# A block-diagonal second attention product and a new order of blocks in a 12-layer windowed-attention stack

**Trace summary.** One profiled execution on the slowest core, in us unless ns is written; L12 is line 12 of the kernel. 1 busy time (PEld: TensorE's weight loads), 2 busy tenths in 40 slices (PEclk: granted clock), 3 DMA queues, 4 the chain that ended last, 5 costly groups with the idle time before them and its releaser, 6 DMA issues. The chain is left out here.

```text
span 853.4 us, 37072 instructions; the slowest of 8 cores (839.5 to 853.4 us)
## 1 busy us (share of the span) xinstructions
PE 794.1 (93%) x14972; PEld 573.0 (67%) x14972; DVE 678.1 (79%) x1255; ACT 633.2 (74%) x1329; POOL 584.1 (68%) x947
## 2 busy tenths in 40 slices
PE   5799999999999999999888889999999999999977
PEld 2367777777778777777632347767766766666764
DVE  4799999999999999996462567777777888788843
ACT  4679899898898998898457266666677777667752
POOL 4998888888888888883120576666677777767720
PEclk9999999999999999999999778888899999999999
DMA  8743434434434434311080021133333333332110
GB/s 239 220 127 90 124 105 117 135 91 126 140 112 122 120 92 117 98 40 40 2 231 19 1 69 46 41 88 90 87 85 97 89 93 86 102 90 65 40 40 10
DMA packets 49338, 79.43 MB, mean 93 GB/s; under 512 B 8720, under 2 KB 15888, under 8 KB 49168
## 3 DMA queue, kind: packets, MB, share of 16 engines
q1 hardware_dynamic: 49168, 77.06, 32.5%
HBM read 34.37 MB, written 9.63 MB: 52 GB/s over the span
## 5 line engine op out<-in xcount | busy, mean ns | idle before, releaser
L1384 POOL TENSOR_TENSOR rot<-t 128x512 f32<-128x512 f32 x168 | 213.0, 1274 | 35.3 <-DVE t L1200 35.2
L1423 POOL TENSOR_TENSOR qkn<-rot,rn 128x512 f32<-128x512 f32 x168 | 173.2, 1042 | 2.1
L980 ACT ACTIVATE sq<-duo 128x512 f32<-128x512 f32 x168 | 100.1, 596 | 58.3 <-PE duo L657 57.5
L1199 DVE TENSOR_TENSOR t<-duo,table 128x512 f32<-128x512 f32 x168 | 114.8, 683 | 31.5 <-POOL table L257 13.7
L1200 DVE TENSOR_TENSOR t<-duo,table 128x512 f32<-128x512 f32 x168 | 114.1, 679 | 0.0
L655 PE MATMUL duo<-w_pair,in_hi 128*128 128x512 f16 x252 | 101.0, 401 | 11.1 <-DVE t L1200 10.1
L690 PE MATMUL duo<-ident,qkn 128*128 128x128 f32 x672 | 103.6, 286 | 4.6 <-ACT pT L1018 2.1
L1206 DVE TENSOR_REDUCE n<-sq 128x16 f32<-128x1024 f32 x84 | 101.7, 1211 | 7.0 <-ACT sq L980 7.0
L656 PE MATMUL duo<-w_pair,in_hi 128*128 128x512 f16 x252 | 100.8, 400 | 0.0
L657 PE MATMUL duo<-w_pair,in_lo 128*128 128x512 f16 x252 | 100.7, 400 | 0.0
L690 PEld LDWEIGHTS duo<-ident,qkn 128*128 128x128 f32 x672 | 77.3, 144 | 30.6 <-issue 8.8
(11 more groups left out here) (167 smaller groups left out, 1647.9 us busy)
## 6 DMA issues: line engine op xcount, KB each, us to landing
arena<-arena SPq DMA_DIRECT2D x168, 128.0 KB
arena<-arena SPq DMA_DIRECT2D x168, 64.0 KB
w_stage<-in_wqkv SPq DMA_DIRECT2D x36, 256.0 KB, 4.4
w_split<-w_pair SPq DMA_DIRECT2D x36, 256.0 KB, 2.5
w_pair<-w_split SPq DMA_DIRECT2D x36, 256.0 KB, 3.2
lw<-in_layer_w SPq DMA_DIRECT2D x24, 256.0 KB, 4.4
lw<-in_layer_w SPq DMA_DIRECT2D x24, 170.5 KB, 2.7
lw<-in_layer_w SPq DMA_DIRECT2D x12, 192.0 KB, 3.2
```

What stands on the lines that cost most here:

```text
L1199: dve.tensor_tensor(t1[:, b, :].rearrange("p (h d) -> p h d", d=DH), src, cos, ALU.mult)
L1384: pool.tensor_tensor(rot[:, c, :], t1[:, c % 2, :], t2[:, c % 2, :], ALU.add).then_inc(pool_add, 1)
L1423: pool.tensor_tensor(qkn[:, c, :].rearrange("p (h d) -> p h d", d=DH), rot[:, c, :].rearrange("p (h d) -> p h d", d=DH), rn[:, c, :].unsqu ...
```

**Starting point.**

| what | before |
|---|---|
| median of 3 runs | 846.77 us (846.12 to 848.34) |
| profiled execution | 855.18 us |
| its span, slowest core (core 6) | 853.4 us |
| spans of all cores | 839.5 to 853.4 us |
| granted clock, cores 0 to 5 / 6 and 7 | 0.986 to 0.992 / 0.955 and 0.954 |
| busy PE, DVE, ACT, POOL (core 6) | 794.1, 678.1, 633.2, 584.1 us |
| instructions | 37072, of them 14972 matmuls |
| instruction queues (q8, q14) | 119 and 51 packets, 1.95 and 0.42 MB |

**Computes.**

```python
def attn_layer(x, Wqkv, qs, ksc, Wo):           # 16 heads of 64, windows of 32
    q, k, v = split(x @ Wqkv)                   # rotary and l2 norm on q and k
    sim = einsum('bhwie,bhwje->bhwij', bq, bk2) * 8   # a window's 32 queries on 64 keys
    attn = softmax(mask(sim), -1)
    out = einsum('bhwij,bhwje->bhwie', attn, bv2)     # the second product
    return out.reshape(b, n, INNER) @ Wo
def ffn(x):                                     # 6 layers, DIM 128
    for i in range(6):
        x = attn_layer(shift_tokens(x), ...) + x
        x = ffn_layer(shift_tokens(x), ...) + x  # layernorm, W1, gelu gate, W2
    return x
x = x + 0.5 * ffn(layernorm(x))                 # stack 0, 512 tokens
x = x + attention(layernorm(x))                 # global, sigmoid scores
x = x + 0.5 * ffn(layernorm(x))                 # stack 1
```

**Patch.** The values are laid out so that one matmul takes two heads: `vw` has, for each window, a 128 x 128 block with one head's values in rows 0 to 63 and the other's in rows 64 to 127, beside each other, and zeros elsewhere. A matmul then has 128 rows of weights, 32 queries and 128 moving columns, and a tile has 32 of them. The two windows that were read in place are copied too, 10 DMAs in a tile for 8. The zeros are written once, at the start. `pe_pv` is counted twice in a tile, so `scale_out` and `store_prob` wait for one half. To make room, the rotary table of stack 1 takes the place of that of stack 0 and is loaded in the global attention, and that stage's operands move from `arena` to `rot`; the rows of Wo are permuted on the host to match. On every engine both lists of blocks have a new order.

```diff
-V_DMAS = 2 * WPT
-IN_PLACE = (1, 3)
+V_DMAS = 2 * (WPT + 1)
 NV = 2
...
-        n_vw = 2 * WPT * CH
+        n_vw = 2 * WPT * 2 * CH
         arena = sb("arena", [P, n_vw + NV * 2 * CH])
-        vw = arena[:, 0:n_vw].rearrange("p (a w c) -> p a w c", a=2, w=WPT)
+        vw = arena[:, 0:n_vw].rearrange("p (a w h c) -> p a w h c", a=2, w=WPT, h=2)
         vtok = arena[:, n_vw:].rearrange("p (s a c) -> p s a c", s=NV, a=2)
         smax = sb("smax", [P, 2, PAIRS])
...
+            def zero_others(engine, p):
+                for h in range(2):
+                    engine.memset(vw[h * KEYS:(h + 1) * KEYS, p, :, 1 - h, :], 0.0).then_inc(vw_zeroed[p], 1)
...
-                            sp.wait_ge(pe_pv, tile_done(T - 2))
+                            sp.wait_ge(pe_pv, tile_done(T - 2, 1, 2))
                         sp.wait_ge(act_v, tile_done(T, par, 2))
-                        sp.dma_start(vw[r:r + WIN, p, 0, :], vtok[P - WIN:P, (T - 1) % NV, par, :]).then_inc(v_loaded[p], 16)
-                        sp.dma_start(vw[r + WIN:r + KEYS, p, 0, :], vtok[0:WIN, T % NV, par, :]).then_inc(v_loaded[p], 16)
-                        for w in (w for w in range(1, WPT) if w != IN_PLACE[par]):
-                            sp.dma_start(vw[r:r + KEYS, p, w, :],
+                        sp.dma_start(vw[r:r + WIN, p, 0, par, :], vtok[P - WIN:P, (T - 1) % NV, par, :]).then_inc(v_loaded[p], 16)
+                        sp.dma_start(vw[r + WIN:r + KEYS, p, 0, par, :], vtok[0:WIN, T % NV, par, :]).then_inc(v_loaded[p], 16)
+                        for w in range(1, WPT):
+                            sp.dma_start(vw[r:r + KEYS, p, w, par, :],
...
                     if half == 0:
+                        pe.wait_ge(dve_sub, tile_done(T, par, 2))
                         if par == 0:
-                            pe.wait_ge(dve_sub, tile_done(T, 1, 2))
                             pe.wait_ge(v_loaded[v], windows_done(T))
                         pe.wait_ge(act_p, tile_done(T, par, 2))
                     for j in range(2 * half, 2 * half + 2):
+                        c = j * P + par * DH
                         for w in range(WPT):
-                            for half_of in range(2):
-                                r = slice(half_of * KEYS, (half_of + 1) * KEYS)
-                                c = j * P + par * DH
-                                v_rows = vtok[r, T % NV, half_of, c:c + DH] if w == IN_PLACE[half_of] else vw[r, v, w, c:c + DH]
-                                last = pe.matmul(sv[half_of][w * WIN:(w + 1) * WIN, c:c + DH],
-                                                 pT[r, 4 * par + j, w * WIN:(w + 1) * WIN], v_rows,
-                                                 start=True, stop=True, skip_group_check=True)
-                    if par == 1 and half == 1:
+                            last = pe.matmul(sv[par][w * WIN:(w + 1) * WIN, j * P:(j + 1) * P].rearrange("q (h d) -> q h d", d=DH),
+                                             pT[:, 4 * par + j, w * WIN:(w + 1) * WIN], vw[:, v, w, :, c:c + DH],
+                                             start=True, stop=True, skip_group_check=True)
+                    if half == 1:
                         last.then_inc(pe_pv, 1)
...
-                    pe.wait_ge(act_o, tile_done(T, 1, 2))
                     for c in range(PAIRS):
+                        if c % 4 == 0:
+                            pe.wait_ge(act_o, tile_done(T, c // 4, 2))
...
+                            turn_qk(t - 1, 3)
+                            project(t, 3)
+                            f_hidden(t - 3)
+                            scores(t - 1, 0)
+                            turn_out(t - 2, 0)
+                            turn_out(t - 2, 1)
+                            f_w2(t - 3)
+                            values(t, 0)
+                            scores(t - 1, 1)
+                            scores(t - 1, 2)
+                            scores(t - 1, 3)
+                            values(t, 1)
+                            out_product(t - 2)
+                            z_centre(t - 4)
+                            project(t + 1, 0)
+                            turn_weights(t)
+                            turn_prob(t - 1, 0)
+                            f_centre(t - 2)
+                            turn_prob(t - 1, 1)
+                            project(t + 1, 1)
+                            z_replicate(t - 5)
+                            turn_qk(t, 0)
+                            f_var(t - 2)
+                            outputs(t - 1, 0, 0)
+                            turn_qk(t, 1)
+                            outputs(t - 1, 0, 1)
+                            f_rep(t - 2)
+                            outputs(t - 1, 1, 0)
+                            z_variance(t - 4)
+                            outputs(t - 1, 1, 1)
+                            project(t + 1, 2)
+                            turn_qk(t, 2)
...
-                def scale_out(T, half_of):
-
-                    r = rsum[:, T % 2, :].rearrange("q (a j h) -> q h j a", a=2, h=2)
-                    dve.wait_ge(pe_pv, tile_done(T))
+                def scale_out(T, par):
+
+                    p = T % 2
                     dve.wait_ge(dve_rs, tile_done(T))
-                    dve.wait_ge(pe_to, tile_done(T - 1, half_of, 2))
-                    dve.tensor_tensor(o_tok[:, half_of, :].rearrange("q (j a d) -> q j a d", a=2, d=DH),
-                                      sv[half_of][:, :].rearrange("q (j a d) -> q j a d", a=2, d=DH),
-                                      r[:, half_of, :, :].unsqueeze(3).broadcast_to([P, 4, 2, DH]), ALU.mult).then_inc(dve_o, 1)
+                    dve.wait_ge(pe_to, tile_done(T - 1, par, 2))
+                    dve.wait_ge(pe_pv, tile_done(T, par, 2))
+                    dve.tensor_tensor(o_tok[:, par, :].rearrange("q (n d) -> q n d", d=DH), sv[par][:, :].rearrange("q (n d) -> q n d", d=DH),
+                                      rsum[:, p, par * PAIRS:(par + 1) * PAIRS].unsqueeze(2).broadcast_to([P, PAIRS, DH]),
+                                      ALU.mult).then_inc(dve_o, 1)
...
```

TensorE's order in stack 0 after the change is the list of calls with a plus sign in the middle of the diff. In stack 1 its order changes so (the conditions `if in_stack(...)` left out, indent cut):

```diff
-f_w2(t - 2)
-values(t, 1)
-turn_qk(t, 1)
 outputs(t - 1, 1, 0)
 outputs(t - 1, 1, 1)
 project(t + 1, 0)
-o_turn(t - 3)
 project(t + 1, 1)
 turn_qk(t, 2)
...
 turn_out(t - 1, 0)
 scores(t, 0)
+o_turn(t - 4)
+turn_out(t - 1, 1)
 scores(t, 1)
-turn_out(t - 1, 1)
 scores(t, 2)
 scores(t, 3)
...
 project(t + 1, 2)
 f_centre(t - 1)
+f_var(t - 1)
 project(t + 1, 3)
-f_var(t - 1)
 turn_prob(t, 0)
 f_rep(t - 1)
+values(t + 1, 0)
+f_hidden(t - 1)
+outputs(t, 0, 0)
 turn_prob(t, 1)
-values(t + 1, 0)
-f_hidden(t - 1)
-outputs(t, 0, 0)
+turn_qk(t + 1, 0)
+f_w2(t - 1)
 outputs(t, 0, 1)
-turn_qk(t + 1, 0)
+values(t + 1, 1)
+turn_qk(t + 1, 1)
```

More of the change, by code:

```diff
@@ L101, in build @@
         centre_w = sb("centre_w", [P, P])
[L102 removed]
+        rope_all = sb("rope_all", [P, TILES[0], 4, DH])
+        rope = [rope_all, rope_all[:, 0:TILES[1], :, :]]
         slot = sb("slot", [P, 2])
@@ L187, in build @@
         dve_sum, dve_rs, dve_o, pe_to = tsem("dve_sum"), tsem("dve_rs"), tsem("dve_o", 2), tsem("pe_to", 2)
-        pe_tp, act_p, pe_pv, act_o = tsem("pe_tp", 2), tsem("act_p", 2), tsem("pe_pv"), tsem("act_o", 2)
+        pe_tp, act_p, pe_pv, act_o = tsem("pe_tp", 2), tsem("act_p", 2), tsem("pe_pv", 2), tsem("act_o", 2)
         pe_wo, dve_x1 = tsem("pe_wo"), tsem("dve_x1")
         v_loaded = [sem(f"v_loaded{i}") for i in range(2)]
-        v_zeroed = sem("v_zeroed")
+        v_zeroed, rope2_loaded = sem("v_zeroed"), sem("rope2_loaded")
+        vw_zeroed = [sem(f"vw_zeroed{p}") for p in range(2)]
         pe_centre, act_sqd, act_xc, pe_var = (tsem(n) for n in ("pe_centre", "act_sqd", "act_xc", "pe_var"))
@@ L636, in dma_program @@
                 sp.wait_ge(v_zeroed, k + 1)
+                for p in range(2):
+                    sp.wait_ge(vw_zeroed[p], 2)
                 for T in range(T0, T_END):
@@ L943, in pe_program @@
                             scores(t, 0)
-                            scores(t, 1)
+                        if in_stack(t - 4):
+                            o_turn(t - 4)
                         if in_stack(t - 1):
@@ L947, in pe_program @@
                         if in_stack(t):
+                            scores(t, 1)
                             scores(t, 2)
@@ L1092, in act_program @@
                     if n == TILES[0]:
+                        if in_stack(t - 2):
+                            store_out(t - 2, 0)
+                        if in_stack(t):
+                            split_next(t)
+                        if in_stack(t - 1):
+                            store_weights(t - 1)
+                        if in_stack(t - 2):
+                            store_out(t - 2, 1)
+                        if in_stack(t):
+                            log_norm(t, 1)
+                        if in_stack(t - 3):
+                            next_high(t - 3)
+                        if in_stack(t):
```

(124 more changed lines are left out.)

207 lines of the change are left out of this document (53 added, 154 removed).

**Predicted.** The prediction took TensorE to bound stack 0, with stack 1 looser at about 1.4 us idle a tile. It summed 846.8 + 5 (stack 0) - 9 (stack 1) = 843 us, range 829 to 858 us.

**Outcome.** Change in run time: +2.6%.

The changed kernel takes 868.75 us (867.97 to 870.97, 4 runs) beside 847.37 us (846.12 to 848.34, 4 runs) for the kernel before: a ratio of 1.0257, 95% interval 1.0233 to 1.0282. It is 2.6% slower. In the profiled execution the cores' spans are 858.4 to 865.7 us at granted clocks of 0.982 to 0.994. In the one before, cores 6 and 7 had a lower clock than the rest, so what follows compares core 1, which had 0.992 both times.

The account below looks back on a forecast made before the run.

Parts of the forecast that it names:

- +5 us in stack 0: Stack 0, bounded by TensorE: the longer second product adds about 0.2 us in each of 24 tiles, about +5 us.
- -9 us in stack 1: Stack 1, with some idle time: the new order gains 0.5 us a tile net of the longer product, 18 tiles.
- in stack 1 the order can pay: Stack 1: the new block order takes half of the 1.4 us idle in a tile and shortens the residual path.
- TensorE pays about 0.2 us more in a tile: Second attention product: 64 new instructions need 1.79 us a tile for 1.58 us, as row halves no longer overlap.
- Halving the count gives nothing back: Second attention product: half the instructions save no time, as each moves 128 columns.
- The zeroing is off the path: Zeroing and extra value copies: both off the path, as DMA was busy 0.28 to 0.40; no time added.
- The table load: Rotary table load between the stacks: hides in the global attention, no time added.
- Splitting the product into four pieces can only add: Stack 0: no idle time to remove, so four pieces among transposes can only add idle time; no separate size.
- The way in which the time would end on the other side: Stack 0 waits of 0.3 us a tile, stack 1 gains nothing: +15 us, about 862 us; slower by over 0.3%: 0.33.

**Why the prediction was wrong.**

The prediction was 843 us (829 to 858) from two terms, +5 us in stack 0 and -9 us in stack 1. Measured were 868.75 us, 21.4 us more than the 847.37 us before. Figures from traces are of core 1; a tile is counted from one out product to the next.

**The main cause is the new block order, and in it TensorE's list of stack 1.** With the lists of all engines put back and the block-diagonal product kept, the kernel took 851.8 us (1.0067 of before, where the whole change has 1.0257). With the new order, the zeroing and the copies kept and the old product put back it still took 866.6 us (1.0249). With TensorE's list of stack 1 alone put back it took 855.07 us (1.0111). So that list is 12 of the 16 us that the order costs. What an order costs hangs on the product in it, though: with only half of the columns moved, in one run, the kernel took 843.55 us in the new order (846.34 us for before beside it). The old order was not run with that product.

**The step that failed: "in stack 1 the order can pay", 0.5 us a tile, -9 us.** I took an order that moves the second feed-forward product forward and splits the out product's wait for one that shortens the path, and gave it half of the idle time that the rows showed. The rows showed how much idle time there was, not that this list would fill it. The reading of the list was off too: the second feed-forward product already stood ahead of half of the attention product, and moved ahead of one more quarter. That brought it no time: it starts 9.23 us after the out product, for 8.97 us before and 9.20 us with the old list in TensorE alone.

Stack 1 takes 319.77 us for 310.18 us, 9.6 us more. A usual tile takes 18.57 us for 18.14 us, and the tiles in which TensorE stops for instructions take 20.3 to 20.9 us for 19.0 to 19.5 us. With the old list in TensorE alone the usual tile takes 18.27 us and three longer ones 19.1 to 19.4 us. Of the 0.30 us between the two lists, 0.18 us are a new wait of a projection for the rotary, which must read its buffer first, and 0.16 us are the attention product in three groups for two (2.18 us for 2.02 us); other differences of some hundredths go both ways. The new list also puts the variance product right behind the centring product, whose square it needs: it waits 0.37 us in each tile. That wait took the place of one of 0.38 us for the probabilities, so it alone explains nothing. Which of the moved blocks brings the wait for the rotary was not tried alone.

**Instruction fetch was left out, and it counts.** The prediction counted instructions for their own time only. TensorE's gaps of 0.9 to 1.7 us in the middle of the scores in stack 1 have no releaser and follow a packet of the instruction queue. With 128 waits that were already satisfied put in front of the same work, tiles 2, 5, 9 and 13 of stack 1 were long on all eight cores, for 3, 6, 10 and 14; tile 6 stayed long on five cores and tile 3 on three. The gaps are 5.4 us of stack 1 after and 2.3 us with the old list. The Trainium skill (Runtime: NRT & Kernel Launch, Instruction fetch mechanics) says that the sequencer fetches 16 KiB blocks through its own DMA queue and that the cost of crossing a block is "mostly hidden". The packets of 16 KB are in this trace; the hiding fails here at some of them, in runs where about 12 ns are between tiny matmuls (64 in 0.79 us). The place alone does not make a gap: with only 64 of the 128 columns moved, the same instructions in the same order had one gap at these places for four, and at the end of tile 3 the packet had begun about 3.4 us ahead of the need, where after the change it had begun 1.1 us ahead. Why a packet comes early or late at the same place, and so why a gap is longer with the new list (1.7 us for 0.6 us at one of them), stays open. That the run of scores is longer is not the reason: with it cut back to two equal runs the kernel took 865.67 us and the gaps stayed.

**"TensorE pays about 0.2 us more in a tile" had the right sign and was too small.** The product took 2.02 us in two pieces and 2.15 us in three groups, for 1.79 us forecast and 1.58 us before. With the old order a tile of stack 0 takes 16.22 us for 15.78 to 15.88 us, and the stack 7.6 us more where +5 us was forecast. The reason given is borne out as far as it was tried: with half of the columns a group of 32 instructions took 0.58 us for 1.01 us, so mostly the columns moved set the time and not the number of instructions. The Trainium skill (TensorEngine Tiling (Array Packing), Key Properties) has tiles "execute LdWeights and Matmul in parallel"; the traces agree in that 32 instructions of 128 columns take 1.01 us here and not 32 x 0.112 = 3.6 us. They do not run four times as fast as full ones, which the forecast had taken: 31.6 ns for 0.112/4 = 28 ns.

**"Halving the count gives nothing back" missed a term.** In stack 1 with the old order the block-diagonal product is 2.6 us faster (307.56 for 310.18 us), with one long tile in place of four, and a wait of 0.20 us in a tile for the stored probabilities is gone. In the new order, putting the old product back gave 866.6 us, the same within the intervals. Its tiny instructions stopped nine times for 8.0 us, and in stack 0 the turn of `rstd` (the layernorm's reciprocal deviation, from GpSimd) starts 6.73 us after the out product with either product. What the product costs depends on the order around it.

**"The zeroing is off the path" was wrong.** VectorE's two zeroings of 1.76 us stand ahead of the first layernorm, and the first out product comes 4.3 us later (57.16 for 52.89 us). DMA shares were no evidence on that, VectorE's own first rows would have been. Put behind VectorE's first work, the layernorm's and the casts of the start, they cost as much (869.33 us). The extra value copies were not taken out alone; TensorE's list of waits shows none of any length for them. The table load did hide: from the last out product of stack 0 to the first of stack 1 it takes 99.31 us for 100.17 us.

**"Splitting the product into four pieces can only add" held.** The new order costs stack 0 another 4.2 us (371.78 for 367.59 us): three tiles of four take 0.26 us more and the fourth 0.12 us. The pieces are 0.13 us of it, and the rest fits the 0.18 us that TensorE stands between the second piece and the turn of `rstd`. The way in which the time would end on the other side was priced at 0.5 us a tile in stack 0, 12 us, and 11.8 us were measured. That match is in part luck: it was 4.8 us for the product and 7.2 us for waits of the order, and came as 7.6 and 4.2 us. For stack 1 it had 0.2 us with the order gaining nothing; that stack 1 could lose by the order was not considered.

**What to carry to other kernels.**

Idle time in a row is room and no forecast: a new static order must be placed against the waits that end it, block by block, before it is given a gain. A block that moves up in the list need not start earlier: look at its start from a fixed row, not at its line. When a program has hundreds of tiny matmuls in a run, look for gaps on TensorE without a releaser and for the instruction queue's packets beside them. Where they can come goes with the place in the stream, so an edit ahead of them, even one that computes nothing, can move them to other tiles. A full engine pays for columns moved: packing two small matmuls into one with zeros halves the count and can still cost time, where the two ran side by side.

**What the runs showed of the hardware.**

- f32 matmuls on 128 rows and 32 columns of weights that move 128 columns, in four column groups, take 1.01 us in 32 instructions, 31.6 ns each; with 64 columns moved 18.1 ns each. The form with 64 rows in two row halves took 0.79/64 = 12.3 ns an instruction with 64 columns.
- A packet of instructions is 16.4 KB. Where TensorE ran out, it went on 2.4 to 2.9 us after the packet's start, though the packet itself took 0.9 to 1.4 us.
- Behind some such gaps the granted clock is at its lower level (0.50, 1.2 for 2.4 GHz) for about 3 us: behind 1.77 us and 1.60 us of standstill in the shifted stream, and behind 1.74 us with the scores in two equal runs, but not behind 1.74 us in the kernel after.
- VectorE zeroed 64 x 2048 f32 in 1.76 us, POOL in about 1.8 us (3.66 us for two).
